# Latent attention with a binary layer: heads' weights turned in three transposes, later heads loaded without copies, binary weights computed behind the fifth head

## The diff under test

Heads' weights: QU's upper 64 rows and VU's 64 rows are loaded into the two halves of one tile, once each, and KU once, for all heads, with four transfers for four heads. A head is turned in three transposes (128 rows, 128 rows, 64 rows). ScalarE's copy becomes two: the first 128 columns, and 192 columns read twice with a repeated access pattern into 384. The binary weights are computed behind head 5 in place of ahead of head 2 on VectorE, and the last four heads' value biases and the output bias behind head 6 in place of ahead of head 4.

```diff
--- before.py
+++ after.py
@@ -197,8 +197,7 @@
                 return early.enter_context(nc.sbuf_tensor(name, shape, dt))
 
             wo = sb_early("wo", [P, NH, HID])
-            qu_a, qu_b, ku, vu = ([sb_early(f"{n}{i}", [P, LOAD_HEADS * HD]) for i in range(2)]
-                                  for n in ("qu_a", "qu_b", "ku", "vu"))
+            qu_a, qb_vu, ku = ([sb_early(f"{n}{i}", [P, LOAD_HEADS * HD]) for i in range(2)] for n in ("qu_a", "qb_vu", "ku"))
             turned = [sb_early(f"turned{i}", [P, 4 * P + 1]) for i in range(2)]
             ffn_rows, ffn_bin, alpha = sb_early("ffn_rows", [P, 2, 2, HID]), sb_early("ffn_bin", [P, 2, HID]), sb_early("alpha", [P, 2])
             ffn, b_rows, bias_acc = ffn_rows[:, 0, :, :], ffn_rows[:, 1, :, :], sb_early("bias_acc", [P, HID])
@@ -265,7 +264,7 @@
         SWAP_DMAS = 4
 
         ROWS_DMAS, REST_DMAS, ROPE_W_DMAS, STACK_DMAS = 3, 7, 5, 2
-        TURN_DMAS = (4, 4, 7, 7)
+        TURN_DMAS = 4
         LOADS = NH // LOAD_HEADS
         cols_ps = o_ps[:, :, :].rearrange("p a b -> p (a b)")
         fold_ps = (u_ps[:, :], o_ps[:, :, :].rearrange("p a b -> p (a b)"))
@@ -459,21 +458,14 @@
                     store(b, 0)
                     store(b, 1)
 
-            def load_heads_again(turn):
-
-                sp.wait_ge(head_turned, (turn - 1) * LOAD_HEADS)
-                heads = slice(turn * LOAD_HEADS * HD, (turn + 1) * LOAD_HEADS * HD)
-                sp.dma_start(qu_a[turn % 2][:, :], W_qu[0:P, heads]).then_inc(turn_loaded[turn], 16)
-                for to, source in ((qu_b, W_qu[P:QC, heads]), (vu, W_vu[:, heads]), (ku, W_ku[:, heads])):
-                    for rows in (slice(0, 64), slice(64, P)):
-                        sp.dma_start(to[turn % 2][rows, :], source).then_inc(turn_loaded[turn], 16)
-
             def load_heads(turn):
 
-                heads = slice(turn * LOAD_HEADS * HD, (turn + 1) * LOAD_HEADS * HD)
-                sp.dma_start(qu_a[turn][:, :], W_qu[0:P, heads]).then_inc(turn_loaded[turn], 16)
-                for to, source in ((qu_b, W_qu[P:QC, heads]), (vu, W_vu[:, heads]), (ku, W_ku[:, heads])):
-                    sp.dma_start(to[turn][0:64, :], source).then_inc(turn_loaded[turn], 16)
+                if turn >= 2:
+                    sp.wait_ge(head_turned, (turn - 1) * LOAD_HEADS)
+                heads, i = slice(turn * LOAD_HEADS * HD, (turn + 1) * LOAD_HEADS * HD), turn % 2
+                for to, source in ((qu_a[i][:, :], W_qu[0:P, heads]), (qb_vu[i][0:64, :], W_qu[P:QC, heads]),
+                                   (qb_vu[i][64:P, :], W_vu[:, heads]), (ku[i][0:64, :], W_ku[:, heads])):
+                    sp.dma_start(to, source).then_inc(turn_loaded[turn], 16)
 
             x_tiles = x[0].rearrange("(t p) d -> p t d", p=P)
             sp.dma_start(x_sb[:, 0:NT // 2, :], x_tiles[:, 0:NT // 2, :]).then_inc(x0_loaded[0], 16)
@@ -482,9 +474,9 @@
             sp.dma_start(w_down[:, :, 0:QC], W_qd.rearrange("(c p) n -> p c n", p=P)).then_inc(down_loaded, 16)
             sp.dma_start(w_down[:, :, QC:QC + KVC], W_kvd.rearrange("(c p) n -> p c n", p=P)).then_inc(down_loaded, 16)
             load_heads(1)
-            load_heads_again(2)
+            load_heads(2)
             stack(0)
-            load_heads_again(3)
+            load_heads(3)
             swap(0, 0)
             first_swaps()
             spread_keys(0)
@@ -621,7 +613,7 @@
                                pattern=[[-1, P]], channel_multiplier=1).then_inc(ident_made, 1)
             pool.tensor_copy(ident_bf[:, :], ident[:, :]).then_inc(ident_made, 1)
             pool.tensor_copy(nat_wc[:, 0:KVC], ident[:, P - KVC:P]).then_inc(ident_made, 1)
-            pool.wait_ge(turn_loaded[0], 16 * TURN_DMAS[0])
+            pool.wait_ge(turn_loaded[0], 16 * TURN_DMAS)
             load_rope_w(qr[:, 0, :], W_qr[0:P, :])
             for rows in (slice(0, 64), slice(64, P)):
                 load_rope_w(qr[rows, 1, :], W_qr[P:QC, :])
@@ -882,7 +874,9 @@
                 if i >= 2:
                     act.wait_ge(fold_full, i - 1)
                 act.activation(turned[i % 2][:, 4 * P:4 * P + 1], cols[:, B_KU + i:B_KU + i + 1], ACT.Identity)
-                act.activation(turned[i % 2][:, 0:4 * P], turn[i % 2][:, :], ACT.Identity).then_inc(turned_w_ready, 1)
+                act.activation(turned[i % 2][:, QA], turn[i % 2][:, QA], ACT.Identity)
+                once = turn[i % 2][:, P:P + 3 * 64].rearrange("p (a c) -> p a c", c=64).unsqueeze(2).to_broadcast([P, 3, 2, 64])
+                act.activation(turned[i % 2][:, P:4 * P].rearrange("p (a b c) -> p a b c", a=3, b=2), once, ACT.Identity).then_inc(turned_w_ready, 1)
 
             def folded_high(i):
 
@@ -1296,17 +1290,17 @@
             folded_low(0)
             folded_low(1)
             value_bias(1)
-            binary_ffn()
             folded_low(2)
             first_down_low(0)
             folded_low(3)
             value_bias(2)
-            value_bias(3)
-            output_bias()
             folded_low(4)
             first_down_low(1)
             folded_low(5)
+            binary_ffn()
             folded_low(6)
+            value_bias(3)
+            output_bias()
             folded_low(7)
             rope(dve, 0, range(0, 3))
             bias_leave()
@@ -1659,16 +1653,12 @@
                 columns = slice(i % LOAD_HEADS * HD, (i % LOAD_HEADS + 1) * HD)
                 to = turn[i % 2]
                 if i % LOAD_HEADS == 0:
-                    pe.wait_ge(turn_loaded[load], 16 * TURN_DMAS[load])
+                    pe.wait_ge(turn_loaded[load], 16 * TURN_DMAS)
                 if i >= 2:
                     pe.wait_ge(turned_w_ready, i - 1)
                 pe.transpose(to[:, QA], qu_a[source][:, columns], ident[:, :])
-                for where, raw in ((QB, qu_b), (VU, vu), (KU, ku)):
-                    if TURN_DMAS[load] == 7:
-                        mm = pe.transpose(to[:, where], raw[source][:, columns], ident[:, :])
-                    else:
-                        for half in range(2):
-                            mm = pe.transpose(to[:, where][:, half * 64:half * 64 + 64], raw[source][0:64, columns], ident[0:64, 0:64])
+                pe.transpose(to[:, P:2 * P], qb_vu[source][:, columns], ident[:, :])
+                mm = pe.transpose(to[:, 2 * P:2 * P + 64], ku[source][0:64, columns], ident[0:64, 0:64])
                 mm.then_inc(head_turned, 1)
 
             def fold(i):
```

## The program it belongs to

```python
xn = layernorm(x)
kv_c = xn @ W_kvd + b_kvd;  q_c = xn @ W_qd + b_qd
keys_c, values = heads(kv_c @ W_ku + b_ku), heads(kv_c @ W_vu + b_vu)
keys_r = rope(heads(kv_c @ W_kr + b_kr));  queries_r = rope(heads(q_c @ W_qr + b_qr))
queries_c = heads(q_c @ W_qu + b_qu)
q, k = concat(queries_c, queries_r), concat(keys_c, keys_r)
probs = softmax(causal(q @ k.T * scale))
attn = merge(probs @ values) @ W_o + b_o
bw = where(weight >= 0, 1, -1) * mean(|weight|, axis=1)
out = x + attn + (xn @ bw.T + ffn_bias)
```

## Where the time went without the edit

| | before |
|---|---|
| median of 3 runs, us | 1447.4 |
| profiled execution, us | 1442.03 |
| its span, us | 1440.2 |
| mean granted TensorE clock | 0.994 |
| TensorE busy, us | 1399.4 (97%) |
| VectorE busy, us | 1156.5 (80%) |
| ScalarE busy, us | 1200.4 (83%) |
| GpSimd busy, us | 996.8 (69%) |

### One profiled run, no edit

How to read it: one execution, slowest core, us unless ns; L and a number is a source line. 1 busy time by engine, 2 the same in 40 slices (tenths; PEclk the granted TensorE clock), 3 DMA queues, 4 the chain that set the end, 5 groups by cost and what they waited for, 6 DMA issues and landing times.

```text
span 1440.2 us, 27672 instructions
## 1 busy us (share of the span) xinstructions
PE 1399.4 (97%) x9826; PEld 1272.0 (88%) x9826; DVE 1156.5 (80%) x2756; ACT 1200.4 (83%) x2539; POOL 996.8 (69%) x573
## 2 busy tenths in 40 slices
PE   6889999999999999999999999999999999999997
PEld 4779999998899999998898999998889999999987
DVE  5768898885778888887677889887677888888887
ACT  3568898997789988898788889899778988888886
POOL 6886777777667767768665777767765777666750
PEclk9899999999999999999999999999999999999999
DMA  9851222212333222221333222221233322221100
GB/s 258 247 132 44 69 58 63 63 48 63 74 97 89 78 63 63 63 54 25 78 99 91 66 67 62 63 64 49 63 74 88 86 59 64 63 63 48 37 24 31
DMA packets 47438, 107.61 MB, mean 75 GB/s; under 512 B 9429, under 2 KB 17926, under 8 KB 47302
## 3 DMA queue, kind: packets, MB, share of 16 engines
q1 hardware_dynamic: 43840, 94.80, 25.8%
q0 software_dynamic: 3296, 11.01, 2.7%
q10 hardware_dynamic: 166, 0.03, 0.0%
HBM read 49.71 MB, written 9.96 MB: 41 GB/s over the span
## 4 chain that ended last, share of the span: by engine, by line
PE 85%; ACT 6%; DVE 3%; POOL 3%; DMA 1%; issue 1%; SPq 1%; DVEq 0%; POOLq 0%; ACTq 0%
PE turn L1500 16%; PE ring L1445 11%; PE u_ps L1518 8%; PE ring L1477 8%; PE ring L1475 8%; PE ring L1476 8%; PE u_ps L1519 8%; PE o_ps L1538 4%; PE o_ps L1539 4%; PE ring L1458 2%; PE ring L1384 2%; ACT probs L763 2%; PE ring L1390 1%; POOL k_rope L348 1%; DVE probs L1034 1%
## 5 line engine op out<-in xcount | busy, mean ns | idle before, releaser
L1034 DVE TENSOR_SCALAR_CACHE_REDUCE probs<-ring,c_t 128x1024 f32<-128x1024 f32 (+7 forms) x512 | 413.9, 809 | 103.3 <-PE ring L1477 99.2
L1044 DVE TENSOR_TENSOR probs_lo<-turn,probs_hi 128x512 fp32r<-128x512 f32 (+1 forms) x640 | 401.3, 630 | 68.9 <-ACT probs_hi L772 64.0
L772 ACT ACTIVATE probs_hi<-turn 128x512 fp32r<-128x512 f32 (+1 forms) x640 | 350.6, 550 | 111.6 <-PE turn L1500 105.9
L763 ACT ACTIVATE probs<-probs,row_min 128x1024 f32<-128x1024 f32 (+7 forms) x512 | 394.3, 771 | 11.6 <-DVE probs L1034 9.1
L1500 PE MATMUL turn<-ident,probs 128*128 128x128 f32 x2304 | 385.5, 275 | 6.0 <-ACT probs L763 3.7
L1500 PEld LDWEIGHTS turn<-ident,probs 128*128 128x128 f32 x2304 | 285.7, 140 | 31.8 <-ACT probs L763 9.1
L1518 PE MATMUL u_ps<-probs_hi,kv_nat 128*128 128x256 f32 x1152 | 313.5, 302 | 0.0
L1519 PE MATMUL u_ps<-probs_lo,kv_nat 128*128 128x256 f32 x1152 | 289.1, 280 | 0.0
L1475 PE MATMUL ring<-k_hi,q_hi 128*128 128x512 f32 (+2 forms) x768 | 279.8, 364 | 0.0
L1477 PE MATMUL ring<-k_hi,q_lo 128*128 128x512 f32 (+2 forms) x768 | 263.6, 343 | 0.0
L1476 PE MATMUL ring<-k_lo,q_hi 128*128 128x512 f32 (+2 forms) x768 | 262.9, 342 | 0.0
(11 more groups left out here) (225 smaller groups left out, 2585.2 us busy)
## 6 DMA issues: line engine op xcount, KB each, us to landing
swapped<-k_rope SPq DMA_DIRECT2D x128, 128.0 KB, 2.3
wv<-wv_scratch SPq DMA_DIRECT2D x62, 256.0 KB, 4.0
wp<-wp_scratch SPq DMA_DIRECT2D x62, 192.0 KB, 3.5
wp<-wp_scratch SPq DMA_DIRECT2D x31, 256.0 KB, 3.1
swapped<-q_y SPq DMA_DIRECT2D x62, 128.0 KB, 2.3
swapped<-q_x SPq DMA_DIRECT2D x62, 128.0 KB, 2.4
k_hi<-qb_kv_hi SPq DMA_DIRECT2D x16, 256.0 KB, 3.4
k_lo<-qb_kv_lo SPq DMA_DIRECT2D x16, 256.0 KB, 5.0
```

Source lines behind the costliest of these rows:

```text
L763: act.activation(p, p, ACT.Exp, scale=-1.0, bias=row_min[:, r:r + 1], accum_out=row_sum[:, g % 4, w, h:h + 1]).then_inc(exp_ready, 1)
L772: act.activation(probs_hi[:, r % 4, 0:width], turn[r % 2][:, 0:width], ACT.Identity).then_inc(turned_hi, 1)
L1034: dve.tensor_scalar(probs_of(g, w, h), ring[slot_of(entry)][:, KEY_COLUMN[qt]:KEY_COLUMN[qt] + keys], c_t[b % 2][:, qt, ds(pair * 2 + h, 1 ...
L1044: dve.tensor_tensor(probs_lo[:, r % 4, 0:width], turn[r % 2][:, 0:width], probs_hi[:, r % 4, 0:width].bitcast(F32), ALU.subtract).then_inc ...
```

## Forecast, written ahead of the run

The start was taken as bound by waits ending in GpSimd's unbroken stretch from 62.0 us until TensorE takes over at 98 us. Starting that stretch 1 to 3 us earlier shifts the rest: 1445.2 us, range 1441.5 to 1448.5.

## Measured

Change in run time: -0.39%.

The changed kernel took 1442.93 us (median of 7 runs, 1438.84 to 1444.51), the kernel before 1447.49 us in the same session: ratio 0.9961, 95% interval 0.995 to 0.9973. In a later session the same pair gave 1442.32 us (12 runs) and 1447.17 us (23 runs): ratio 0.9974, interval 0.9961 to 0.9986. So the kernel is faster by 0.26 to 0.39%, some 4 to 5.5 us, and both intervals leave 1 out.

What follows compares the result with a forecast made beforehand.

Steps and rivals of the forecast that it cites:

- Only the first 100 us change, the rest shifts with them.: Whole kernel: the change acts only in the first 100 us; the steady part behind is TensorE's and merely shifts.
- SyncE's queue holds the swap; three issues fewer give about 3 us; stacking can start about 2 us earlier.: Start: loading heads 12 to 15 delays k_rope's swap; fewer issues give 3 us, moved binary weights let stacking start 2 us earlier.
- TensorE loses 0.1 to 0.4 us of turning a head.: Turning heads on TensorE: one full or three small transposes fewer a head, 0.1 to 0.4 us saved.
- ScalarE pays 0.2 us a head for splitting its copy.: ScalarE's copy of turned heads: splitting one 594 ns copy costs an estimated 0.2 us a head, mostly in idle time.
- Counting from the store that head 6 waits for, head 9 is done at 58.7 to 60.2 us.: VectorE's chain behind a store landing at 46.9 us: done at 60.2 against 61.4, or 58.7 if landing 1.5 us earlier.
- The sum of 13.3 us behind that store: VectorE's work counted from head 6's store: head 6, biases, head 7, rope operations, bias result, heads 8 and 9.
- The strongest way to be slower: head 7 comes 2 us later behind the biases, and the time is 1449.: Start: late head 7 makes GpSimd's fourth store slip into VectorE's rope, time 1449; slower by over 0.2% had chance 0.14.
- GpSimd works without a break from its fifth store on, so all the gain there shifts the end.: From 62.0 us GpSimd runs unbroken until TensorE takes over at 98 us; starting 1 to 3 us earlier shifts the rest.
- its 1 to 3 us: Start: GpSimd's unbroken stretch, opened by the fifth store, begins 1 to 3 us earlier, and the rest shifts with it.
- The chances: Whole kernel time: 0.36 for faster by over 0.2%, 0.50 for within 0.2%, 0.14 for slower by over 0.2%.

## Afterwards

### Why the prediction held in its range and missed the size

**The main cause, outright.** The start of the kernel, up to the point where TensorE takes over for good, is shorter. With two profiles each, the start ended at 96.95 and 101.10 us before and at 95.51 and 94.10 us after: 4.2 us less in the mean, where the medians fell by 4.6 and 4.9 us. The rest of the kernel took 1342.0 to 1345.6 us in all eight profiles; that spread is as wide as the gain, but its means are 1343.5 us before and 1343.2 us after. Two profiles of one kernel differ by up to 4.2 us themselves, so the split by parts rests on the times of many runs. By these the larger share comes from turning heads in three transposes and loading without copies: alone it gave a ratio of 0.9978 (0.9967 to 0.999), about 3.2 us. VectorE's new order alone gave 0.9991 (0.9978 to 1.0004), which cannot be told from no change. With both but six needless transfers put back the ratio was 0.9985 (0.9973 to 0.9997).

**"Only the first 100 us change, the rest shifts with them."** Right, by the numbers above.

**"SyncE's queue holds the swap; three issues fewer give about 3 us; stacking can start about 2 us earlier."** The mechanism was right, and the first term nearly so. Seven transfers for the last four heads held SyncE for 8.0 to 9.6 us in four profiles, four transfers for 4.8 to 7.1 us in four: 2.7 us less in the mean, though only 0.85 us less in the first profile after. The swap of k_rope was nevertheless issued at 42.38 and 39.45 us in place of 47.31 and 48.54, 5 to 9 us earlier, because stacking ahead of it moved too: in the first profiles from 34.3 to 30.2 us, 4.1 us where 2 were forecast. These 4.1 us are the low part of the latent keys, done that much earlier. Two us of it are the high part, which ScalarE began at 27.78 us in place of 29.78; the turning of the first four heads, from 11.93 to 15.81 us in place of 12.37 to 17.53, gives 1.7 of them (1.3 of shorter work, 0.4 of an earlier landing). The other 2.1 us are VectorE, which reached the low part 2.1 us after the high part was ready when it first had to compute the binary weights (4.4 us), and at once after the change. Neither reaches far alone: with VectorE's order alone, stacking was issued at 32.8 us but the swap at 46.9.

**"TensorE loses 0.1 to 0.4 us of turning a head."** Right in size, but the prediction put nothing of it into its sum. The four first heads were turned at the pace of the lower clock level (a transpose of 128 columns took 0.47 us there and 0.27 later), and they stand at the head of the chain of waits, so their 1.3 us is a direct gain (before, then after; the last line of each is the first fold):

```profile
12.37 0.47 PE L1665 MATMUL turn<-ident,qu_a 128*128 128x128 f32 x1 [5.07 <-DMA ku<-in_L_attn_W_ku]
...
17.53 0.69 PE L1684 MATMUL u_ps<-turned 128*128 128x65 f32 x2
```

```profile
11.93 0.48 PE L1659 MATMUL turn<-ident,qu_a 128*128 128x128 f32 x1 [4.92 <-DMA ku<-in_L_attn_W_ku]
...
15.81 0.69 PE L1674 MATMUL u_ps<-turned 128*128 128x65 f32 x2
```

**"ScalarE pays 0.2 us a head for splitting its copy."** Too dear. From the start of the copy to its end it took 0.64 us (13.13 to 13.77) in place of 0.58, since the second instruction starts 0.16 us behind the first while that is still under way. The busy times of the two add up to 0.74 us and mislead.

**"Counting from the store that head 6 waits for, head 9 is done at 58.7 to 60.2 us."** The sum of 13.3 us behind that store was good: it took 13.5 us (44.3 to 57.8), 12.9 of them on VectorE. Its anchor was off. The prediction held the store's landing at 46.9 us, or 1.5 us less under fewer transfers; ScalarE's half of head 6 was released at 44.3 us and head 9 done at 57.8, in the second profile at 55.6 (before, then after):

```profile
46.95 0.28 ACT L895 ACTIVATE wp_parts<-u_ps 128x128 fp32r<-128x128 f32 x1 [2.10 <-DMA wv_scratch<-wv_parts]
```

```profile
44.32 0.28 ACT L889 ACTIVATE wp_parts<-u_ps 128x128 fp32r<-128x128 f32 x1 [4.06 <-DMA wv_scratch<-wv_parts]
```

It was not that the store landed faster: from the second pair's first issue to the release it took 8.1 us before and 8.2 after. It was issued 2.75 us earlier, at 36.09 us in place of 38.84, and 2.0 us of that are a contention between VectorE and GpSimd that the prediction left out. With the binary weights at 27.6 to 32 us, GpSimd's first set of rope columns ran from 29.23 to 32.65 us (3.4 us) and its second from 35.18 to 38.55 beside the value biases; after the change they took 2.4 us each (28.49 to 30.89 and 33.41 to 35.79). The other 0.7 us is an earlier start. In the kernel before:

```profile
30.44 0.89 DVE L1256 TENSOR_TENSOR ffn_bin<-ffn_bin,ffn_rows 128x512 f32<-128x512 f32 x1
```

```profile
30.74 0.76 POOL L590 TENSOR_TENSOR wp<-kr,wp 128x64 fp32r<-128x64 f32 x1
31.47 0.91 POOL L589 TENSOR_TENSOR wp<-qr,wp 128x128 fp32r<-128x128 f32 x1
```

With the old order put back alone, single subtractions of GpSimd again took 0.76 and 0.91 us in place of 0.32 and 0.45. The Trainium skill (SBUF — State Buffer, "Who interferes with whom") says that a VectorE instruction with two SBUF inputs contends with a GpSimd instruction that reads SBUF, for the read interface that they share. By that rule the trace agrees: the slow subtractions lie beside VectorE's tensor_tensor of the binary weights, itself 0.89 us in place of 0.69. Lifting the contention was not enough by itself: with VectorE's order alone the first two sets took 2.4 and 2.6 us, but they began later, the store was issued at 38.86 us, and the third set, now beside the binary weights, took 3.7 us in place of 2.4.

**"The strongest way to be slower: head 7 comes 2 us later behind the biases, and the time is 1449."** It did not happen in the changed kernel, where head 7 was done at 49.5 us in place of 50.3, since head 6 came 2.6 us earlier. With VectorE's order alone head 7 was done at 53.1 us, 2.8 us later than before, but the time was 1444.54 us, no longer than before.

**"GpSimd works without a break from its fifth store on, so all the gain there shifts the end."** This step failed. In the one profile that the prediction read, two chains of waits, GpSimd's own and TensorE's to the second pair's rope, ended together: GpSimd was free at 87.3 us, and the swapped copies behind ScalarE's copy at 81.36 us were just there. In all seven other profiles GpSimd waited for those copies, 1.4 to 2.8 us. From the start of GpSimd's rope to the end of the start it took 9.6 us in every profile. So the end of the start is set by TensorE, whose speed there depends on its clock. After the change the fifth store came 3.65 us earlier, and the linear products only 1.54 us, as the folds ran at the lower level behind a wait of 2.86 us. But the same loss stood in the kernel before: in its second profile TensorE waited 4.68 us, ran at the lower level until 69 us, and the start ended at 101.1 us. Measured by the medians the gain is 4.6 and 4.9 us; measured from the lucky profile it is 2.3 us of span. The forecast of 1445.2 us subtracted its 1 to 3 us from the median, which was the right base, but had read them off an execution 5.4 us faster than that median, a difference that it did not question. That the measured time lies in the range is therefore in part luck: the fifth store moved by 3.65 us, more than the 1 to 3 us forecast, and in the first profile after only 1.4 us of it reached the end of the start.

**The chances.** Half was put on a change within 0.2% and 0.36 on faster. The first interval (ratio 0.995 to 0.9973) lies wholly beyond 0.2%, that of the later session reaches back to 0.14%.

**Left open.** The turns and the transfers were not run apart, so how the larger share divides between them is not shown. How much VectorE's order adds on top of the other two is not resolved: 0.9978 without it, 0.9974 and 0.9961 with it, in different sessions. The part of the clock could not be isolated: with 24 needless transposes in TensorE's wait the ratio was the same, 0.9974, though nine of the twelve runs had a clock of 0.994 or more and took 1436.71 to 1442.61 us.

### What to carry to other kernels

Look whether the profiled execution lies among the timed ones. Here it was over 4 us faster than all seven of its session, and only 3 of the 70 later runs of the same kernel were as fast. Its chain of waits was the lucky one, and another chain that ended with it was the usual one. In a start in which several engines hand work around, count every queue that the change touches (here SyncE's, whose issues for the last four heads took 1.2 to 2.8 us each), and see which engine's second operand comes from SBUF beside a GpSimd that reads there. A gain off TensorE shows up on TensorE only as far as its clock lets it: here 2.1 of 3.65 us went where TensorE ran its folds at the lower level behind a longer wait.

### What the runs showed of the hardware that was not expected

- The same program ended its start at 96.95 and at 101.10 us, with head 9 only 1.2 us apart. What differed was where TensorE's clock was at the lower level: from 40.6 to about 50 us in one, with 60 to 72 us at full clock; in the other for a shorter time behind 41 us and again until about 69 us. There the folds behind the wait began 1.2 us later than in the first (61.75 against 60.54 us) and the linear products 3.3 us later (66.15 against 62.82). The table by stretches of the changed kernel shows the clock recovering between 60 and 68 us (stretch, its length, busy time of TensorE, of its weight loads, VectorE, ScalarE and GpSimd, then the granted clock, the DMA share and GB/s):

```profile
60.00:64.00 4.00, 4.00 (x16) 3.47 (x16) 3.06 (x12) 1.30 (x5) 3.11 (x10) 0.75 0.87 259
64.00:68.00 4.00, 4.00 (x26) 3.25 (x25) 2.83 (x3) 1.13 (x5) 3.31 (x10) 1.00 0.83 273
```

- In stretches of 4 us the clock reads 0.50, 1.00 or a mixture. It fell behind waits of 1.0 to 4.7 us, but not behind each: after a wait of 1.9 us for the bias products it stayed up in the first profile after (two matmuls in 0.67 us), and it was down in the kernel with added transposes, with the same wait of 1.9 us (1.18 us). The Trainium skill (TensorE: Matmul & The Clock Gate, "What's actually happening") describes the gate as throttled by default and released by activity, with two levels and a point of change that varies from run to run; the rows agree.
- The row of the granted clock does not tell everything. It reads 1.00 in the first 24 us of every profile, though two matmuls of 256 columns took 1.20 us there (at 17.11 us in the first profile after), as they do where the row reads 0.50, and 0.68 us where TensorE is fast. The durations of like matmuls are the surer sign.
- A GpSimd cast that takes 0.23 us took 1.25 us at 53.25 us of the kernel before, beside VectorE's rope, as long as VectorE's operation of 1.23 to 1.28 us itself: the two seem to go one after the other, not side by side at half speed.
- One transfer's issue on SyncE's queue took from 0.35 to 2.8 us, and a slow one also holds up those issued behind it. That the DMA engines are full does not decide it alone: in the first profile after the four issues of 35 to 42 us took 1.2 to 2.8 us at a DMA share of 0.92 to 1.03, and those at 16.3 to 18 us 0.47 to 0.60 us, though the share from 16 to 20 us was 1.04.
